# The attention's output projection as seven float32r products instead of three in float32

## The edit

The projection's weights and the transposed output are each kept as a rounded float32r value and a rest, and `project` calls `seven`. The weights come through the staging buffers as two more pieces of the attention's weight set; GpSimd splits them for the first layer, ScalarE and VectorE for the others, inside MLP passes. The channels' tail of `o_tok` is copied twice behind itself, so that one transpose puts it on three groups of 32 rows. ScalarE rounds the transposed output, and VectorE forms its rests from PSUM (`rest_of_output`), after which the new semaphore `t_ol` lets TensorE go on. The buffers lie in the part of slot 1 that the attention leaves free.

```diff
@@ -60,7 +60,7 @@
 STAGE = F
 W2_PIECES = ((0, 4), (4, 8), (8, FT))
 SPLIT_AT = ((2, 4, 6, 8), (1, 3))
-ATTENTION_AT = 3
+ATTENTION_AT = ((1, 3), (1, 6), (2, 3), (2, 6), (3, 3))
 
 
 PASSES = [(l, 0, c, 0, c % 2) for l in range(2) for c in range(CHUNKS)]
...
@@ -148,6 +146,16 @@
         wv_t = at("wv_t", v_at + 2 * KM * C, [TK, C], F32R)
         att_end = v_at + (2 * KM + 1) * C
 
+        wp_at, o_at = slots[1] + SLOT - (2 * KM + 1) * C, slots[1] + 2 * KM * F + F + W2_PIECES[0][1] * C
+        wp_h = at("wp_h", wp_at, [P, KM, C], F32R)
+        wp_l = at("wp_l", wp_at + KM * C, [P, KM, C], F32R)
+        wp_t = at("wp_t", wp_at + 2 * KM * C, [TK, C], F32R)
+        o_h = at("o_h", o_at, [P, KM, T], F32R)
+        o_l = at("o_l", o_at + KM * T, [P, KM, T], F32R)
+        o_tl = at("o_tl", o_at + 2 * KM * T, [TK, T], F32R)
+        assert att_end <= o_at and o_at + (2 * KM + 1) * T <= slots[1] + 2 * KM * F + F + FT * C
+        assert wp_at >= slots[1] + 2 * KM * F + F + (FT + W2_PIECES[0][1]) * C
+
 
         h_at = [room((2 * KM + 1) * CN) for _ in range(2)]
...
@@ -300,7 +308,7 @@
         for _ in range(2 * E - 1):
             sets_before.append(sets_before[-1] + MLP_PIECES)
         by_pool = sets_before[1]
-        tails = {sets_before[w] + KM for w in range(len(sets_before) - 1)}
+        tails = {sets_before[w] + KM for w in range(len(sets_before) - 1)} | {sets_before[2 * l] + KM + 2 for l in range(LAYERS)}
 
         def staged_count(i):
 
@@ -354,10 +362,13 @@
                 stage_free(i + KM)
                 tail_rows(i + KM, qkv[KM * P:C, :], a[L[l]["qkvb"]], 3 * C)
                 if l:
-                    sp.wait_ge(s["t_pr"], l * B * LT)
-                sp.dma_start(wp[0:KC, :, :], a[L[l]["proj"]].rearrange("(k p) n -> p k n", p=KC)).then_inc(s["l_wp"], 16)
-                sp.dma_start(wp[KC:KC + 1, KT - 1, :], a[L[l]["projb"]].rearrange("(o n) -> o n", o=1)
-                             ).then_inc(s["l_wp"], 16)
+                    mlp_gates(l - 1, 2)
+                proj = a[L[l]["proj"]]
+                stage_free(i + KM + 1)
+                load(i + KM + 1, stage[(i + KM + 1) % 2][:, 0:KM * C].rearrange("p (k n) -> p k n", k=KM),
+                     proj[0:KM * P, :].rearrange("(k p) n -> p k n", p=P))
+                stage_free(i + KM + 2)
+                tail_rows(i + KM + 2, proj[KM * P:C, :], a[L[l]["projb"]], C)
 
             def attention_gate(l, b):
                 t = b + l * B
...
@@ -451,7 +461,7 @@
 
             if n < FIRST[2]:
                 l, c = PASSES[n][0], PASSES[n][2]
-                return (2 * l + 2, c - 1) if c and m == ATTENTION_AT else None
+                return (2 * l + 2, ATTENTION_AT.index((c, m))) if (c, m) in ATTENTION_AT else None
             pair, second = divmod(n - FIRST[2], 2)
             w = FIRST_PAIR_SET + pair
             if w > FIRST_PAIR_SET + 2 * E - 2 or m not in SPLIT_AT[second]:
@@ -465,6 +475,11 @@
         def piece_views(w, j):
 
             x, r = stage[(sets_before[w] + j) % 2], slice(2 * TAIL, TK - 1)
+            if w in (2, 4) and j == KM + 1:
+                x = x[:, 0:KM * C].rearrange("p (k n) -> p k n", k=KM)
+                return [(x, wp_h[:], x, wp_h[:], wp_l[:])]
+            if w in (2, 4) and j == KM + 2:
+                return [(x[0:TK, 0:C], wp_t[:], x[r, 0:C], wp_t[r, :], wp_t[r, :])]
             if w in (2, 4):
                 qk, v = x[:, 0:2 * C].rearrange("p (h d) -> p h d", d=HD), x[:, 2 * C:3 * C]
                 if j < KM:
@@ -531,6 +546,16 @@
                 pool.tensor_tensor(wqk_t[r, :, 0:HD], qk[r], wqk_t[r, :, 0:HD], ALU.subtract)
                 pool.tensor_tensor(wv_t[r, :], v[r], wv_t[r, :], ALU.subtract).then_inc(s["w_done"], 1)
                 pool.wait_ge(s["w_done"], i + KM + 1)
+                x = staged(i + KM + 1)[:, 0:KM * C].rearrange("p (k n) -> p k n", k=KM)
+                pool.tensor_copy(wp_h[:], x).then_inc(s["w_hi"], 1)
+                rounded()
+                pool.tensor_tensor(wp_l[:], x, wp_h[:], ALU.subtract).then_inc(s["w_done"], 1)
+                pool.wait_ge(s["w_done"], i + KM + 2)
+                x = staged(i + KM + 2)
+                pool.tensor_copy(wp_t[:], x[0:TK, 0:C]).then_inc(s["w_hi"], 1)
+                rounded()
+                pool.tensor_tensor(wp_t[r, :], x[r, 0:C], wp_t[r, :], ALU.subtract).then_inc(s["w_done"], 1)
+                pool.wait_ge(s["w_done"], i + KM + 3)
                 pool.sem_inc(s["w_set"], 1)
 
...
@@ -622,9 +648,8 @@
                 def output_transposed(t):
 
                     act.wait_ge(s["t_oT"], t + 1)
-                    for k in range(KT):
-                        last = act.activation(o_t[0:KC, k, :], hps(k), ACT.Copy)
-                    last.then_inc(s["t_oTe"], 1)
+                    act.activation(o_h[:].rearrange("p k t -> p (k t)"), ps[:, 0, :], ACT.Copy)
+                    act.activation(o_tl[0:TROWS, :], ps[0:TROWS, 1, 0:T], ACT.Copy).then_inc(s["t_oTe"], 1)
 
                 def projected(b, which, half):
 
...
@@ -1045,8 +1069,18 @@
                     dve.wait_ge(s["t_o"], t * LT + lt + 1)
                     op = ps[:, bank, :].rearrange("p (h e) -> p h e", h=H)
                     link(V.reciprocal(rcp[:, lt, :], op[:, :, ONE]))
-                    V.tensor_tensor(o_tok[:, lt, :].rearrange("p (h d) -> p h d", h=H), op[:, :, 0:HD],
-                                    rcp[:, lt, :].unsqueeze(2).broadcast_to((P, H, HD)), ALU.mult).then_inc(s["t_on"], 1)
+                    link(V.tensor_tensor(o_tok[:, lt, 0:C].rearrange("p (h d) -> p h d", h=H), op[:, :, 0:HD],
+                                         rcp[:, lt, :].unsqueeze(2).broadcast_to((P, H, HD)), ALU.mult))
+                    V.tensor_copy(o_tok[:, lt, C:XW].rearrange("p (r c) -> p r c", r=2),
+                                  o_tok[:, lt, KM * P:C].unsqueeze(1).broadcast_to((P, 2, TAIL))).then_inc(s["t_on"], 1)
+
+                def rest_of_output(t):
+
+                    dve.wait_ge(s["t_oTe"], t + 1)
+                    V.tensor_tensor(o_l[:].rearrange("p k t -> p (k t)"), ps[:, 0, :], o_h[:].rearrange("p k t -> p (k t)"),
+                                    ALU.subtract)
+                    r = slice(TAIL, 2 * TAIL)
+                    V.tensor_tensor(o_tl[r, :], ps[r, 1, 0:T], o_tl[r, :], ALU.subtract).then_inc(s["t_ol"], 1)
 
                 def update(b, lt, bank=MISC):
 
@@ -1108,6 +1142,7 @@
                     maximum(b, 6)
                     maximum(b, 7)
                     if b:
+                        rest_of_output(b - 1 + l * B)
                         update(b - 1, 0)
                     add_maxima(b, 1)
 
@@ -1247,6 +1282,8 @@
                             into_x(n - 1)
                         if head and m == 0:
                             layer_norm(CT, CT, units_m[l] + CB)
+                        if head and m == TAIL_T + 2:
+                            rest_of_output((l + 1) * B - 1)
                         if head and m == 3:
                             for lt in range(LT):
                                 update(B - 1, lt, lt)
...
@@ -1519,22 +1555,21 @@
                 def output_transpose(t):
 
                     pe.wait_ge(s["t_on"], t * LT + LT)
-                    for k in range(KT):
-                        for lt in range(LT):
-                            last = pe.transpose(ps[0:KC, k // 2, (k % 2) * T + lt * P:(k % 2) * T + (lt + 1) * P],
-                                                o_tok[:, lt, k * KC:(k + 1) * KC], ident[:])
+                    for lt in range(LT):
+                        cols = slice(lt * P, (lt + 1) * P)
+                        for k in range(KM):
+                            pe.transpose(ps[:, 0, k * T + lt * P:k * T + (lt + 1) * P], o_tok[:, lt, k * P:(k + 1) * P], ident[:])
+                        last = pe.transpose(ps[0:TROWS, 1, cols], o_tok[:, lt, KM * P:XW], ident[:])
                     last.then_inc(s["t_oT"], 1)
 
                 def project(t, lt, bank=MISC):
 
-                    pe.wait_ge(s["t_oTe"], t + 1)
+                    pe.wait_ge(s["t_ol"], t + 1)
                     if bank == MISC and lt:
                         pe.wait_ge(s["t_pre"], t * LT + lt)
-                    for k in range(KT):
-                        kk = KC + (k == KT - 1)
-                        last = pe.matmul(ps[:, bank, 0:C], o_t[0:kk, k, lt * P:(lt + 1) * P], wp[0:kk, k, :],
-                                         start=(k == 0), stop=(k == KT - 1))
-                    last.then_inc(s["t_pr"], 1)
+                    cols = slice(lt * P, (lt + 1) * P)
+                    seven(ps[:, bank, 0:C], ((lambda k: o_h[:, k, cols]), (lambda k: o_l[:, k, cols]), (lambda: o_tl[:, cols])),
+                          ((lambda k: wp_h[:, k, :]), (lambda k: wp_l[:, k, :]), (lambda: wp_t[:]))).then_inc(s["t_pr"], 1)
 
                 def qk(b, which, half):
 
@@ -1542,7 +1577,7 @@
                     if half == 0:
```

(20 more changed lines are left out.)

## The program it belongs to

```python
h = _modulate(_layernorm(x), shift_msa, scale_msa)
qkv = h @ W_qkv + b_qkv
qkv = qkv.reshape(b, l, 3, H, D)
q, k, v = (qkv[:, :, 0], qkv[:, :, 1], qkv[:, :, 2])
scores = jnp.einsum('blhd,bmhd->bhlm', q * scale, k)
attn = jax.nn.softmax(scores, axis=-1)
o = jnp.einsum('bhlm,bmhd->blhd', attn, v).reshape(b, l, c)
x = x + gate_msa * (o @ W_proj + b_proj)
```

## Where the time went without the edit

| | |
|---|---|
| median of 3 runs | 1887.84 us (1887.1 to 1889.0) |
| profiled execution, its own time | 1889.22 us |
| its span | 1887.3 us |
| TensorE busy | 1724.9 us, 91% |
| VectorE busy | 1186.9 us, 63% |
| ScalarE busy | 793.0 us, 42% |
| GpSimd busy | 20.3 us, 1% |
| output projection (L1535), TensorE | 88.0 us, 288 records |
| mean granted clock of TensorE | 0.956 |

### Profiler output for the unedited kernel

One profiled execution on the slowest core, in us unless ns is written; L12 is line 12 of the kernel. 1 busy time (PEld: TensorE's weight loads), 2 busy tenths in 40 slices (PEclk: granted clock), 3 DMA queues, 4 the chain that ended last, 5 costly groups with the idle time before them and its releaser, 6 DMA issues. The chain is left out here.

```text
span 1887.3 us, 32739 instructions
## 1 busy us (share of the span) xinstructions
PE 1724.9 (91%) x13313; PEld 1418.5 (75%) x13313; DVE 1186.9 (63%) x3411; ACT 793.0 (42%) x1357; POOL 20.3 (1%) x37
## 2 busy tenths in 40 slices
PE   8778977999989998999989998999989999999998
PEld 4457855777767986777759876777668999999997
DVE  6888855677755655777746655777744644645434
ACT  2000023555544544555545444555443444544432
POOL 0300000000000000000000000000000000000000
PEclk9999996999988997999979987999979999999999
DMA  5131000000001100010010000100012211131100
GB/s 147 35 71 50 1 1 1 10 21 23 4 6 37 40 16 1 14 32 8 8 38 21 20 17 1 30 17 11 5 42 70 67 42 51 42 104 54 48 7 26
DMA packets 36119, 58.46 MB, mean 31 GB/s; under 512 B 4517, under 2 KB 30448, under 8 KB 35970
## 3 DMA queue, kind: packets, MB, share of 16 engines
q1 hardware_dynamic: 35970, 56.38, 10.7%
HBM read 53.78 MB, written 2.53 MB: 30 GB/s over the span
## 5 line engine op out<-in xcount | busy, mean ns | idle before, releaser
L1147 DVE TENSOR_TENSOR mid_l<-mid,mid_h 128x512 fp32r<-128x512 f32 x216 | 148.7, 692 | 267.2 <-ACT mid L724 266.0
L1075 DVE TENSOR_REDUCE nmax<-ps 128x4 f32<-128x1024 f32 x192 | 235.1, 1224 | 100.4 <-PE ps L1580 99.6
L723 ACT ACTIVATE mid_h<-ps 128x512 fp32r<-128x512 f32 x216 | 129.7, 600 | 383.8 <-PE ps L1481 383.2
L642 ACT ACTIVATE p_t<-ps 128x1024 f32<-128x1024 f32 x192 | 196.9, 1026 | 170.9 <-PE ps L1606 170.8
L1729 PE MATMUL ps<-w_h,mid_h 128*128 128x288 f32 x864 | 257.4, 298 | 9.7 <-DVE mid_l L1147 7.2
L1729 PE MATMUL ps<-w_h,mid_l 128*128 128x288 f32 x864 | 256.9, 297 | 0.0
L1729 PE MATMUL ps<-w_l,mid_h 128*128 128x288 f32 x864 | 256.6, 297 | 0.0
L1729 PEld LDWEIGHTS ps<-w_h,mid_h 128*128 128x128 f32 x864 | 164.4, 190 | 21.0 <-DVE mid_l L1147 12.0
L1729 PEld LDWEIGHTS ps<-w_l,mid_h 128*128 128x128 f32 x864 | 164.3, 190 | 8.8
L1729 PEld LDWEIGHTS ps<-w_h,mid_l 128*128 128x128 f32 x864 | 163.9, 190 | 0.0
L1606 PE MATMUL ps<-q_r,k_r 32*128 32x256 f32 x768 | 131.8, 339 | 24.9 <-ACT p_t L642 22.5
(11 more groups left out here) (284 smaller groups left out, 3425.7 us busy)
## 6 DMA issues: line engine op xcount, KB each, us to landing
stage<-in_L_cond_w_dram SPq DMA_DIRECT2D x36, 576.0 KB
stage<-in_L_cond_w_dram SPq DMA_DIRECT2D x36, 144.0 KB
gate_a<-mods_scratch SPq DMA_DIRECT2D x24, 144.0 KB, 3.5
gate<-mods_scratch SPq DMA_DIRECT2D x24, 144.0 KB, 4.0
x_sb<-in_x_dram SPq DMA_DIRECT2D x1, 2304.0 KB, 23.7
stage<-in_L_cond_W_fc_dram SPq DMA_DIRECT2D x4, 576.0 KB
out_dram<-x_sb SPq DMA_DIRECT2D x4, 576.0 KB, 3.6
w_nat<-in_L_cond_W_dram SPq DMA_DIRECT2D x4, 567.0 KB
```

The costliest lines, as they stand in the source:

```text
L642: act.activation(p_t[:, n % PSLOTS, :, :, :], ps[:, EXACT:EXACT + 2, :].rearrange("p i (m t) -> p i m t", m=LT), ACT.Exp, scale=SCALE).the ...
L723: act.activation(mid_h[:, m % RING, :], ps[:, 2 + m % 2, :], ACT.Gelu_apprx_tanh)
L1075: V.tensor_reduce(nmax[:, :, 2 * p:2 * p + 2, ONE].rearrange("p l i -> p i l"), ps[:, MAXIMA:MAXIMA + 2, :].rearrange("p i (l t) -> p i l ...
L1147: V.tensor_tensor(mid_l[:, m % RING, :], mid32[:, m % RING, :], mid_h[:, m % RING, :], ALU.subtract).then_inc(s["m_lo"], 1)
```

## Measured

The kernel now needs 3.3% more time.

The changed kernel takes 1951.09 us (median of 4 runs, 1946.88 to 1953.19); the kernel before takes 1887.71 us beside it. The ratio is 1.0329, with a 95% interval of 1.0315 to 1.0344: 63 us slower, where 35 us were forecast. The profiled execution took 1949.82 us, its span is 1947.8 us.

What follows compares the result with a forecast made beforehand. TensorE, busy for 91% of the span, was taken to bound the kernel; -18 + 52 + 4 + 3 = +41 us, less about 6 for waits gone, gave 1923 us, 8 times in 10 between 1907 and 1936.

Steps and rivals of the forecast that it cites:

- that the wait appears, where, how often and how long: Attention, first product of a batch: TensorE empty 2.46 us for VectorE's last maximum and two rests, 21 times, +52 us.
- that the product gets cheaper: Output projection: seven float32r products take 1.19 us against 1.57 us for three float32, 48 times, about -18 us.
- a gap was priced as its own length: Attention, before a batch's first product: 2.46 us of empty TensorE counted as 2.46 us of time, 21 times, +52 us.
- the small terms: Output transposes +4 us, last batch of each layer in the MLP +3 us, present short waits gone about -6 us.
- the transposes of the output: Attention: tail copy and a further normalisation wait may hold these by some 0.2 us, 21 times, +4 us.
- the last batch in the MLP: In the MLP, the last batch of each layer may wait about 1 us, +3 us.
- waits given back: On TensorE: running later, it finds some of its present short waits gone, about -6 us.
- The way to the other side: VectorE's rests hidden behind work TensorE has at hand, leaving only cheaper products: about 1870 us; faster by over 0.2%: 0.06.

## Afterwards

### Why the prediction was wrong

The changed kernel takes 63 us more, where 35 us more were forecast. The cause is one wait and what it does to TensorE's clock. The first product of a batch waits for VectorE's rests of the output, which stand behind the last maximum of the half. TensorE is empty for 2.35 us there, 21 times, and at or near the end of each gap its granted clock falls to half for 3.4 us. With the rests moved ahead of the maximum, and nothing else altered, the kernel took 1880.8 us instead of 1951.1, which is 7 us less than the 1887.7 us of the kernel before. With only the wait added to the kernel before, and none of the new products, it took 1975.0 us.

**Right: that the wait appears, where, how often and how long.** The forecast had the product wait 2.46 us for the last maximum and the rests, 21 times, 52 us. The trace after has 21 waits of 2.35 us, 49.4 us in all.

**Right: that the product gets cheaper.** The second product of a batch, which doesn't wait, takes 1.19 us (514.43 to 515.62 in the trace after), as the value projection did, where three float32 products took 1.57 to 1.66 us. The forecast took 0.38 us off each of 48 products, 18 us. By the trace before, most second products of a batch took 1.65 us and not 1.57 us, which makes about 20 us; no run isolates it. Under waits of the same length the new form of the projection took 24 us less than the old one (1951.1 against 1975.0 us), but there the clock's falls differ too.

```profile
514.43 0.53 PE L1518 MATMUL ps<-wp_h,o_h 128*128 128x288 f32 x2
...
515.62 0.38 PE L1641 MATMUL ps<-q_r,k_r 32*128 32x256 f32 x2
```

**The step that failed: a gap was priced as its own length.** "2.46 us of empty TensorE" was the whole price in the sum, and the work behind the gap was taken at the speed it had before. In its place: the granted clock falls from 1.00 to 0.50 close to where TensorE starts again (0.5 us before to 1.4 us after it), and stays there for 3.4 us, in each of the 21 places. With the gap filled by unneeded products, so that the product still started when it did but TensorE hardly stood idle, the kernel took 1912.7 us: 38 us of the loss were the clock, 1.8 us for each gap on average. By the busy time it is 32 us, 1.5 us for each gap: with the rests moved ahead of the maximum TensorE was busy for 1700.4 us, and in the changed kernel, with the same instructions, for 1732.7 us. With that term the forecast's sum of 41 us (18 us off for the products, 52 us for the wait, 7 us for smaller terms) becomes 73 to 79 us before the small terms are corrected.

That a gap alone isn't the price shows inside one kernel. In the kernel before with only the wait added, a batch whose wait of 2.35 us was followed by no fall of the clock took 33.8 us; with 3.4 us at the lower level it took 35.4 to 35.5 us, and with 6.8 us 36.6 to 37.0 us, against 31.4 us without the wait.

The clock's share can also be read from the mean granted clocks. The changed kernel spends (1 - 0.938) × 1947.8 × 2 = 242 us at the lower level if all of its loss is at that level; with the filled gap it is (1 - 0.960) × 1910.6 × 2 = 153 us. The third decimal is rounded, which is worth up to 2 us in each. Of the 89 us between them 72 us are the 21 stretches of 3.4 us. The 89 us cost half their length, 44 us, if TensorE sets the time throughout; 37 us are measured between the two spans. The Trainium skill, page "TensorE: Matmul & The Clock Gate", section "HAM oscillation — how this bites in real kernels", has this form of loss, in which every burst of products starts cold after a wait, and prices it in the same way, at half of the throttled time. By that price the traces agree roughly: 44 against 37 us. The waits in that section's example are DMA waits of about 3 to 5 us; here 2.35 us were followed by the lower clock 21 times of 21.

**Right in sum, by luck: the small terms.** The forecast had +4 us for the transposes of the output, +3 us for the last batch in the MLP and -6 us for waits given back. TensorE waited 9.9 us more for the normalised output (12.7 against 2.8 us) and 9.6 us less for the exponentials (36.7 against 46.3 us); in the MLP it waits for no rest at all, and the MLPs took 129.1 and 129.1 us against 130.1 and 128.4 us. The three had +1 us together and measured about nothing, but each was off by 3 to 6 us, and the errors cancelled.

**What stays open.** 49 us of waits, 38 us of clock and -18 us of products make 69 us, and 63 us were measured; with the 32 us of the busy time they make 63 us. Which of the two is the clock's part is not known to better than these 6 us. The kernel with the rests moved shows 12.6 us of waits less 18 to 20 us of products, -5 to -7 us, and its median is 7 us lower. But inside the attentions its batches take 31.3 us, against 31.4 us before; the difference lies at the beginnings and ends of the layers. Its mean granted clock was 0.959 in the profiled run against 0.956, some 12 us less at the lower level and so up to 6 us; four other runs of the kernel before with 0.960 still had spans of 1885.1 to 1887.2 us against its 1877.4 us, so the clock alone doesn't explain it. Why the clock falls for 3.4 us, for 6.8 us or not at all beside equal gaps was not isolated either.

**The way to the other side** named in the prediction, that hidden rests would leave only the gain, is what the moved rests nearly did: 1880.8 us where 1870 us were given. The wait of 0.60 us that is left, 12.6 us in all, is enough to account for the 11 us between them.

### What to carry to other kernels

Price a gap on a busy TensorE at its length and at what it does to the clock behind it: here 2.35 us of idle time cost another 1.5 to 1.8 us on average. When a product gets a new producer on another engine, look at what that engine does just ahead of it: if that work itself depends on TensorE's last instruction, put the producer in front, into the idle time that the engine has while it waits for TensorE. A wait that can't be moved may be filled with products whose result is overwritten; here 294 of them made the kernel 38 us faster.

### What the runs showed of the hardware

- In attentions in which TensorE is otherwise almost always busy, an idle stretch of 2.35 us went with a granted clock of 0.5 (1.2 GHz) beside it: 21 times of 21 in the changed kernel, 16 times of 21 in the kernel before with the wait alone. Idle stretches of 0.60 us and of 0.30 us in the same place did not, in any of 21 places each.
- The clock fell late in the gap or behind it: in the changed kernel between 0.5 us before and 1.4 us after the product's start. Most of the slow stretch lies on useful work.
- Not every gap costs the same. In the kernel before with the wait alone, a batch takes about 33.8, 35.5 or 36.6 us with the same wait of 2.35 us in each, as the clock is at its lower level for 0, 3.4 or 6.8 us beside it; in the changed kernel, with 3.4 us each time, it is 34.3 to 34.4 us in the first two layers and 34.1 us in the third.
- Seven float32r products of 288 columns take 1.19 us of TensorE in this kernel, three float32 products of the same columns 1.57 to 1.66 us.
